# A shared overflow tile for two units of nodes, sums set instead of zeroed, unbounded scatters and 16-bit rank codes in a graph network kernel

### What is the reference?

```python
def gcn_layer(h, W, b):
    h = h @ W
    msg = h[src] * norm[:, None]
    out = jax.ops.segment_sum(msg, dst, num_segments=n)
    return out + b
...
m = m + mask * (xj @ W[r])            # typed layer, four types
out = jax.ops.segment_sum(m * edge_weight[:, None], dst, num_segments=n)
...
a_in = jax.ops.segment_sum(feat_in[src] * iw[:, None], dst, num_segments=n)
a_out = jax.ops.segment_sum(feat_out[dst] * ow[:, None], src, num_segments=n)
```

### Which lines change?

- Units are paired. A pair has 8 + 1 + 8 tiles: its two units share the ninth, so an odd unit gathers no tile of its own for the excess. The shared rows lie in a buffer of their own (two of them), and semaphores and loops go round in fours.
- The shared tile comes first in a unit's sums, and where nothing stands before it, its products set the sums; the products with zeros are gone. The column codes of a pair run from 0 to 2,047.
- The scatters of the placement stage have no bound: edges without a slot in the first round go to places of their own behind the tiles.
- The one-hot rows of the placement stage are compared with 16-bit codes; the codes of a chunk are copied together. Counts of the shared tiles go over 25 pairs instead of 49 units.

```diff
 TILES = J + 1
-CAP = TILES * P
+GROUPS, WIDE = -(-NG // 2), 2 * J + 1
+AT = GROUPS * WIDE
+RINGS = 4
 ROUNDS = 1 + -(-(EDGES - 2 * P) // P)
-R_EXTRA = NG * CAP
-SLOTS = R_EXTRA + (ROUNDS - 1) * NG * P
+R_EXTRA = AT * P
+SLOTS = R_EXTRA + (ROUNDS - 1) * GROUPS * P
...
-        self.slots = {s: sb(f"slots_{s}", [P, NG + 2, TILES, MW], I32) for s in ("fwd", "rev")}
-
-        self.gath = [[sb(f"gath_{p}_{k}", [P, D], F32) for k in range(TILES)] for p in range(2)]
+        self.slots = {s: sb(f"slots_{s}", [P, GROUPS + 2, WIDE, MW], I32) for s in ("fwd", "rev")}
+
+        self.gath = [[sb(f"gath_{p}_{k}", [P, D], F32) for k in range(J)] for p in range(2)]
+        self.share = [sb(f"gath_share{p}", [P, D], F32) for p in range(2)]
...
-                                pay[s][:, c * UN + u, :], None, bounds_check=R_EXTRA - 1,
-                                oob_is_err=False).then_inc(s_sent[i][u], 16)
+                                pay[s][:, c * UN + u, :], None).then_inc(s_sent[i][u], 16)
...
+                link(dve.tensor_scalar(fold[:, 0:NB], m.iota[0:EP, 0:NB], -2.0, 255.0, ALU.mult, ALU.add)).wait()
+                link(dve.scalar_tensor_tensor(out=raw[:, 0:NB], in0=m.iota[0:EP, 0:NB], scalar=256.0, in1=fold[:, 0:NB],
+                                              op0=ALU.is_ge, op1=ALU.mult)).wait()
+                link(dve.tensor_tensor(code[:, :], m.iota[0:EP, 0:NB], raw[:, 0:NB], ALU.add))
...
+                def keys(i, n):
+                    at = bass.ds(i * (UN * 2 * NS) + 2 * NS, n * 2 * NS)
+                    dve.tensor_copy(near[:, 0:n, :].rearrange("p u k -> p (u k)"),
+                                    key[:, :, :].rearrange("p t k -> p (t k)")[:, at]).then_inc(s_near, 1)
+                    dve.wait_ge(s_near, i + 1)
+                    dve.sem_inc(s_order, 1)
 
                 def hots(i, u, static):
                     c = i * UN + u
                     if not (static and c < RING):
                         dve.wait_ge(s_rest, c - RING + 1)
-                    for n, s in enumerate(names):
-                        dve.tensor_scalar(hot[u % RING][:, n, :], m.iota[0:EP, 0:NB], col(blk[s], c), None, ALU.is_equal)
-                    for n, s in enumerate(names):
-                        last = dve.tensor_scalar(hotc[u % RING][:, n, :], m.iota[0:EP, 0:P], col(place[s], c), None,
+                        dve.sem_inc(s_order, 1)
+                    at = key[:, 0, :] if u == 0 else near[:, u - 1, :]
+                    for n in range(NS):
+                        dve.tensor_scalar(hot[u % RING][:, n, :], code[:, :], at[:, n:n + 1], None, ALU.is_equal)
+                    for n in range(NS):
+                        last = dve.tensor_scalar(hotc[u % RING][:, n, :], code[:, 0:P], at[:, NS + n:NS + n + 1], None,
                                                  ALU.is_equal)
                     last.then_inc(s_hot, 1)
...
-                    dve.tensor_tensor(hotg[:, :, :], m.iota[0:EP, None, 0:NG].to_broadcast([EP, NS * UN, NG]),
-                                      gov8[:, :, None].to_broadcast([EP, NS * UN, NG]), ALU.is_equal).then_inc(s_hotg, 1)
+                    dve.tensor_tensor(hotg[:, :, :], m.iota[0:EP, None, 0:GROUPS].to_broadcast([EP, NS * UN, GROUPS]),
+                                      gov8[:, :, None].to_broadcast([EP, NS * UN, GROUPS]), ALU.is_equal).then_inc(s_hotg, 1)
...
+                    link(dve.tensor_tensor(put8[:, :], put8[:, :], col(aside, i * (NS * UN), NS * UN), ALU.min)).wait()
...
+class Turn(int):
+
+
+    def __new__(cls, par, ring, lap):
+        self = super().__new__(cls, par)
+        self.ring, self.lap = ring, lap
+        return self
+
+
+def turned(gp, n):
+
+    return gp * RINGS + n, Turn(n % 2, n % RINGS, gp + n // RINGS), gp * 2 + n // 2
+
+
+def slots_of_rings(eng, ahead, slot):
+
+    ahead(*turned(0, 0))
+    ahead(*turned(0, 1))
+    slot(turned(0, 0), None)
+    ahead(*turned(0, 2))
+    slot(turned(0, 1), turned(0, 0))
+    with eng.Fori(0, (NG - 5) // RINGS) as gp:
+        for n in range(2, 2 + RINGS):
+            ahead(*turned(gp, n + 1))
+            slot(turned(gp, n), turned(gp, n - 1))
+    for g in range(NG - 3, NG):
+        if g + 1 < NG:
+            ahead(*turned(0, g + 1))
+        slot(turned(0, g), turned(0, g - 1))
+    slot(None, turned(0, NG - 1))
+
+
+def rings(eng, body):
+
+    with eng.Fori(0, NG // RINGS) as gp:
+        for n in range(RINGS):
+            body(*turned(gp, n))
+    body(*turned(0, NG - 1))
+
+
+def place(par, k):
+
+    return k if par == 1 else (k - 1) % TILES
...
-        def row(par, k, at):
-            pool.indirect_dma_start(self.m.gath[par][k][:, :], None, self.table,
-                                    bass.IndirectOffsetOnAxis(ap=at, axis=0)).then_inc(self.s_gath[par][k], 16)
+        def row(rows, at, done):
+            pool.indirect_dma_start(rows[:, :], None, self.table,
+                                    bass.IndirectOffsetOnAxis(ap=at, axis=0)).then_inc(done, 16)
 
         def several(g, par, gi):
             base = pool.snap(rc * gi)
+            if par == 1:
+                pool.wait_ge(self.s_summed[0], (rc * (gi + 1) + 1) * TILES)
+                pool.sem_inc(self.s_order[0], 1)
             with pool.Fori(base, base + rc) as n:
                 pool.wait_ge(self.s_idx[par], n + 1)
                 pool.wait_ge(self.s_summed[par], (n + 1) * TILES)
                 pool.sem_inc(self.s_order[0], 1)
-                for k in range(TILES):
-                    row(par, k, self.idx[par][:, 0, k:k + 1])
+                at = place(par, 0)
+                row(self.m.share[par.ring // 2], self.idx[par][:, 0, at:at + 1], self.s_share[par.ring])
+                for k in range(J):
+                    at = place(par, k + 1)
+                    row(self.m.gath[par][k], self.idx[par][:, 0, at:at + 1], self.s_gath[par][k])
 
         with pool.If(rc < 2):
             for g in range(NG):
-                par, gi = g % 2, g // 2
-                for k in range(TILES):
-                    pool.wait_ge(self.s_summed[par], gi * TILES + k + 1)
-                    row(par, k, self.all[:, g, k, self.word:self.word + 1])
+                g, par, gi = turned(0, g)
+                pool.wait_ge(self.s_summed[par], gi * TILES + 1)
+                if par == 0:
+                    row(self.m.share[par.ring // 2], self.all[:, gi, J, self.word:self.word + 1], self.s_share[par.ring])
+                else:
+                    pool.sem_inc(self.s_share[par.ring], 16)
+                for k in range(J):
+                    pool.wait_ge(self.s_summed[par], gi * TILES + k + 2)
+                    row(self.m.gath[par][k], self.all[:, gi, par * J + place(par, k + 1), self.word:self.word + 1], self.s_gath[par][k])
         with pool.If(rc > 1):
-            pairs(pool, several)
-
-    def at(self, g):
-        return slice(g, g + 1) if isinstance(g, int) else bass.ds(g, 1)
-
-    def fill_idx(self, dve, par, g):
-
-        dve.tensor_copy(self.idx[par][:, :, :], self.all[:, self.at(g), :, self.word]).then_inc(self.s_idx[par], 1)
-
-    def fill(self, dve, par, n, g):
+            rings(pool, several)
...
     def onehots(self, dve, par, n):
 
         dve.wait_ge(self.s_slots[par], n + 1)
         for k in range(TILES):
-            c = slice(k * P, (k + 1) * P) if k < J else slice(0, GN)
-            out = self.hot[par] if k < J else self.hot_all[par]
-            node = self.val[par][:, 0, k, 0:1]
+            c = slice((k - 1) * P, k * P) if k else slice(0, GN)
+            out = self.hot[par] if k else self.hot_all[par]
+            at, codes = place(par, k), self.m.iota[:, par * GN:(par + 1) * GN]
+            node = self.val[par][:, 0, at, 0:1]
             if self.weight is None:
-                ins = dve.tensor_scalar(out[:, c], self.m.iota[:, c], node, None, ALU.is_equal)
+                ins = dve.tensor_scalar(out[:, c], codes[:, c], node, None, ALU.is_equal)
             else:
-                w = self.val[par][:, 0, k, self.words - 1:self.words]
-                ins = dve.tensor_scalar(out[:, c], self.m.iota[:, c], node, w, ALU.is_equal, ALU.mult)
+                w = self.val[par][:, 0, at, self.words - 1:self.words]
+                ins = dve.tensor_scalar(out[:, c], codes[:, c], node, w, ALU.is_equal, ALU.mult)
             ins.then_inc(self.s_hot[par], 1)
...
-    def sums(self, pe, rc, g, par, gi):
-        base = pe.snap(rc * gi)
-        agg, rows, hot, hot_all = self.agg[par], self.m.gath[par], self.hot[par], self.hot_all[par]
-
-        def add(out, w, x):
-            return pe.matmul(out, w, x, start=False, stop=True, skip_group_check=True)
-        with pe.Fori(base, base + rc) as n:
-            for k in range(TILES):
-                pe.wait_ge(self.s_gath[par][k], (n + 1) * 16)
-                pe.wait_ge(self.s_hot[par], n * TILES + k + 1)
+    def sums(self, pe, rc, g, par, gi, fresh=False):
+        base, lap = pe.snap(rc * gi), pe.snap(rc * par.lap)
```

(108 more changed lines are left out.)

73 lines of the change are left out of this document (40 added, 33 removed).

### Where does the old version spend its time?

One profiled execution on the slowest core, in us unless ns is written; L12 is line 12 of the kernel. 1 busy time (PEld: TensorE's weight loads), 2 busy tenths in 40 slices (PEclk: granted clock), 3 DMA queues, 4 the chain that ended last, 5 costly groups with the idle time before them and its releaser, 6 DMA issues. The chain is left out here.

```text
span 6644.5 us, 109508 instructions
## 1 busy us (share of the span) xinstructions
PE 5372.2 (81%) x25608; PEld 3631.2 (55%) x25729; DVE 4286.8 (65%) x15080; ACT 2904.3 (44%) x6470; POOL 4689.0 (71%) x4401
## 2 busy tenths in 40 slices
PE   6888888846799899987777999798967777776776
PEld 4555555445566555544445777565645555554554
DVE  8989888868566444446667999588843434334444
ACT  5666666568577622224442222477732323221000
POOL 4777777743677577757776777677767767776776
PEclk9999998978899999998888999899977878777777
DMA  1000000056699888867775565588844434444555
GB/s 40 3 3 3 3 3 3 3 196 256 243 363 364 330 282 310 308 251 275 276 280 188 211 218 213 214 299 298 289 134 142 140 128 140 143 142 150 181 178 158
DMA packets 355629, 1222.86 MB, mean 184 GB/s; under 512 B 102862, under 2 KB 110432, under 8 KB 329908
## 3 DMA queue, kind: packets, MB, share of 16 engines
q1 hardware_dynamic: 216724, 982.46, 40.1%
q0 software_dynamic: 138784, 239.18, 14.0%
HBM read 597.10 MB, written 623.29 MB: 184 GB/s over the span
## 5 line engine op out<-in xcount | busy, mean ns | idle before, releaser
L707 POOL DMA_INDIRECT gath<-table_a,slots_fwd x1323 | 1315.3, 994 | 494.4 <-issue 359.6
L707 POOL DMA_INDIRECT gath<-table_b,slots_fwd x882 | 913.6, 1036 | 325.5 <-issue 249.3
L707 POOL DMA_INDIRECT gath<-typed,slots_fwd x882 | 865.5, 981 | 371.3 <-issue 254.8
L276 POOL DMA_INDIRECT meta_fwd<-pay_fwd,idx x400 | 499.0, 1248 | 236.9 <-issue 170.7
L707 POOL DMA_INDIRECT gath<-table_b,slots_rev x441 | 481.4, 1092 | 167.7 <-issue 133.5
L432 ACT ACTIVATE hotw<-hotc,part_fwd 125x128 bf16<-125x128 bf16 x1200 | 394.2, 391 | 454.0 <-DVE hotc L345 453.3
L276 POOL DMA_INDIRECT meta_rev<-pay_rev,idx x400 | 489.5, 1224 | 121.9 <-issue 121.9
L453 PE MATMUL p_weights<-hot,hotw 125*128 125x392 bf16 x2400 | 475.4, 335 | 34.9 <-ACT hotw L432 14.2
L394 DVE CUSTOM_DVE_ANT_0 junk<-p_rank,hot 125x392 f32<-125x392 f32 x800 | 416.8, 557 | 93.5 <-PE p_rank L453 93.4
L802 PE MATMUL gcn_agg<-gcn_onehot,gath 128*128 128x128 f32 x1568 | 292.4, 312 | 171.4 <-DMA gath<-table_a,slots_fwd 87.6
L1796 ACT ACTIVATE gcn_h<-gcn_hb,dinv 128x128 f32<-128x128 f32 x784 | 239.8, 388 | 358.7 <-DVE gcn_hb L1772 354.5
(11 more groups left out here) (320 smaller groups left out, 13324.5 us busy)
## 6 DMA issues: line engine op xcount, KB each, us to landing
typed<-gcn_first_tab SPq DMA_DIRECT2D x49, 2048.0 KB
typed<-rgcn_first_tab SPq DMA_DIRECT2D x49, 2048.0 KB
gate_sums<-gate_out_u SPq DMA_DIRECT2D x49, 1024.0 KB
gated_u<-gate_sums SPq DMA_DIRECT2D x49, 1024.0 KB, 7.2
table_a<-dense_a SPq DMA_DIRECT2D x49, 512.0 KB, 2.7
x_state<-dense_x SPq DMA_DIRECT2D x49, 512.0 KB, 3.6
gcn_first_xt<-x_state SPq DMA_DIRECT2D x49, 512.0 KB
x_state<-gcn_first_xo SPq DMA_DIRECT2D x49, 512.0 KB
```

The costliest lines, as they stand in the source:

```text
L276: pool.indirect_dma_start(m.meta[s][:, :], bass.IndirectOffsetOnAxis(ap=idx[:, at:at + 1], axis=0), pay[s][:, c * UN + u, :], None, bounds ...
L707: pool.indirect_dma_start(self.m.gath[par][k][:, :], None, self.table, bass.IndirectOffsetOnAxis(ap=at, axis=0)).then_inc(self.s_gath[par] ...
```

### How fast was the old version?

| | before |
|---|---|
| median of 3 runs | 6647.15 us (6621.45 to 6657.61) |
| profiled execution | 6646.23 us, span 6644.5 us |
| TensorE busy | 5372.2 us (81%) |
| VectorE busy | 4286.8 us (65%) |
| ScalarE busy | 2904.3 us (44%) |
| GpSimd busy | 4689.0 us (71%), 4401 instructions |
| mean granted TensorE clock | 0.891 |

### What did the forecast say?

VectorE, with GpSimd close behind, was taken to bound placement, and GpSimd's gathers the layers, with TensorE 96% busy in the first. 6,647 - 250 - 200 = about 6,200 us, range 6,020 to 6,430.

### Did it help?

The edit cost 157.1% of the run time.

| | before | after |
|---|---|---|
| median | 6640.79 us (10 runs) | 17074.64 us (17068.28 to 17086.34, 10 runs) |
| ratio | | 2.5709, 95% interval 2.5671 to 2.5746 |
| profiled span | 6644.5 us | 17077.9 us |
| TensorE busy | 5372.2 us (81%) | 9194.6 us (54%) |
| GpSimd busy, instructions | 4689.0 us (71%), 4401 | 8868.2 us (52%), 8732 |

What follows compares the result with a forecast made beforehand.

Steps and rivals of the forecast that it cites:

- which side of the limit the pairs fall on: Shared tiles: excess estimated at 72 on average, spread 26, against 128 slots; all 50 pair totals fitting taken as likelier.
- the case, a total beyond 128 in one pair: Shared tile: one pair total over 128 makes the round count 2, every layer gathers twice; slower given 0.15.
- the two gains that were forecast: Placement stage minus 250 us from faster columns; layers minus 200 us from 192 fewer gathers.
- The price of that side: Layers with two rounds: 3,528 more gathers at 1.33 us, near 10,900 us for the kernel.
- the prediction's term for the gathers: Layers with two rounds: 3,528 more gathers at 1.33 us each.
- Placement: -250 us foretold: Placement stage: VectorE falls to about 2.4 us a column, GpSimd takes over; 2.75 to 2.8 us over 400 columns.
- The main term that was mis-sized: Placement scatters on GpSimd: 3.0 us a column if unchanged, 2.6 us if unbounded scatters fall to the gather's 1.3 us.
- The starting point: Placement stage before the change: first 1,370 us or so, VectorE about 3.4 us a column, GpSimd 3.0 us.
- the half that was assumed: Placement comparisons on VectorE: 16-bit inputs run at half the time or less, giving about 2.4 us a column.
- The passes: -200 us foretold: Layers: 24 of 441 gathers go, 192 in all at 1.33 us; 255 us if all on the path, 200 counted.

### Why was the prediction wrong?

**The main cause.** The changed kernel runs two rounds where it ran one, since one pair of units holds 153 edges of excess for the 128 slots that it now shares (before, no unit held more than 98 of 128). With the round count kept at 1, which left out 25 edges, the otherwise unchanged new kernel took 6409.39 us, against 17074.64 us with two rounds and 6640.79 us before. The second round is worth +10,665 us, all the rest of the change -236 us (6409.39 us against 6645.41 us for the kernel before in the same session). With a round count for each edge stream, so that only the one pass over the reverse stream ran two rounds, no edge was left out and the kernel took 8939.52 us.

**The step that failed: which side of the limit the pairs fall on.** The prediction named the case, a total beyond 128 in one pair, and took the other side as the likelier, with 0.15 for slower. Its own figures said otherwise. A mean of 72 with a spread of 26 puts 128 only 2.15 spreads up, where a normal curve leaves about 1.6%; with 24 full pairs in each of two streams that is 0.75 pairs expected over, slightly better than even odds of at least one. The prediction compared the limit with one pair's average, and the kernel's condition is on the largest of 48: here 153, one pair over, and with it two rounds for every unit of every pass. The counted means were 70 and 70 with spreads of 26 and 34, so the estimate of the mean was good. Nor was it bad luck with this draw: the same count over 400 other seeds of the reference's inputs finds a pair beyond 128 in 294 of them.

Had the pairs fitted, the forecast of 6,200 us would have looked better than it was: the 6409.39 us with one round lie 21 us inside the range of 6,020 to 6,430, but the two gains that were forecast, 250 and 200 us, came to 75 and 166 us.

**The price of that side was also too low: 10,900 us foretold, 17,075 measured.** It counted 3,528 more gathers at 1.33 us, the pace of a stream that never stops. Two things were left out.

First, the second round has a placement stage of its own: 800 more scatters, 1,370 us, in which GpSimd works alone. It goes through all edges again for 25 of them.

Second, the code for several rounds isn't pipelined as the code for one is. With one round a gather waits for the sum of its own tile only, two units are in flight, and a gcn pass takes 549 to 589 us for 49 units, 11 to 12 us each. With two, both rounds of a unit use the same buffers, so that the second round's gathers start only when the first is summed and the new indices are copied; in the changed kernel an odd unit's first round also waits for the even unit's last sum, since the two share a buffer. Of the four rounds of a pair, only the even unit's first starts without a wait, 0.3 us behind the gather before it. The second round of an even unit in the last pass of the changed kernel, and the start of the odd unit's first (start, us, engine, line, operation; idle before in brackets):

```profile
16001.56 0.94 POOL L784 DMA_INDIRECT gath_share<-table_a,gcn_last_idx  x1 [7.60 <-DVE gcn_last_idx L821]
...
16011.60 0.94 POOL L784 DMA_INDIRECT gath<-table_a,gcn_last_idx  x1 [0.30 <-issue]
...
16018.08 0.79 PE L893 MATMUL gcn_last_agg<-gcn_last_onehot,gath 128*128 128x128 f32 x2 [0.63 <-DMA gath<-table_a,gcn_last_idx]
...
16019.13 0.17 DVE L821 COPY gcn_last_idx<-slots_fwd 128x9 int32 x1 [16.13 <-PE gcn_last_agg L893]
...
16019.99 1.78 POOL L784 DMA_INDIRECT gath_share<-table_a,gcn_last_idx  x1 [7.45 <-issue]
```

GpSimd has waited 7.60 us for the indices of this round, is done with its nine gathers after 11.0 us, then idles 7.45 us while the last rows land and are summed. How long such waits are differs by pass. Two groups of the gated pass, as the page has them (count | busy us, mean ns | idle us before, by what ended it):

```profile
L784 POOL DMA_INDIRECT gath<-table_b,gated_idx x784 | 779.9, 995 | 238.9 <-issue 238.9
L784 POOL DMA_INDIRECT gath_share<-table_b,gated_idx x98 | 94.1, 960 | 909.4 <-DVE gated_idx L821 724.6
```

The idle time before a round's first gather is 499 us in the last pass and 909 us in the gated one, 5.1 and 9.3 us a round, and 5,322 us over the 784 rounds of all eight passes. Before, GpSimd waited 362 us in these passes, so 4,960 us are new. The gathers themselves with the 0.3 us of issue between them went from 4,573 to 8,737 us, 4,164 us more for 3,528 gathers, 1.18 us each. Both together are 9,124 us, which is the measured 9,118 us of the passes within 6 us: the prediction's term for the gathers was about right (4,692 us), and the waits, which it put at nothing, were as large again. That such waits come with a second round and not with the new order was shown by forcing an empty second round on the old kernel, whose units share nothing: 17330.26 us. With a shared buffer for each unit, so that the odd unit's wait is gone, the changed kernel took 16665.23 us, 409 us less.

The Trainium skill, "Perfetto Trace Analysis", section "DMA Instruction — SWDGE (GPSIMD)", says that the profiled end of such a DMA is the end of descriptor generation and not of the data movement. This trace agrees: a gather's row is 0.94 us, while its rows land 2.4 to 7.1 us after issue (median 4.0). A price per gather read from the row holds only where the landing is hidden by other gathers; the prediction carried it over to a code path that waits for it.

**Placement: -250 us foretold, -75 us measured** (the dense stage starts at 1,294 us instead of 1,369 us, in the kernel with one round). The prediction had the mechanism: VectorE gets faster and GpSimd takes over. The main term that was mis-sized is the scatter, expected to fall about halfway from 1.5 to 1.3 us without its bound. Its median went from 1189 to 1187 ns, its pace stayed at 1.5 us, and with 800 of them the stage is a chain of 1,205 us on GpSimd. The price was taken from gathers, which have no bound either but are another operation; that they are cheaper said nothing of the bound. The starting point was mis-sized as well: the forecast took the whole 1,370 us for 400 columns, of which the scatters span 1,284 us, 3.2 us a column. They now span 1,205 us, 3.0 us a column, where 2.75 to 2.8 was foretold; the two errors are about 86 and 90 us. VectorE, foretold to go from 3.4 to 2.4 us a column, ended its ranking 212 us earlier, which is 0.53 us a column, and most of that fell off the path.

The comparisons fell by less than the half that was assumed, in the median from 421 to 316 ns for 392 elements and from 278 to 243 ns for 128. Of this the Trainium skill, "VectorE: DVE Perf Modes", section "What auto-detection actually checks", says that a one-source operation on 32-bit data in SBUF already runs at two elements a cycle and goes to four if all of it is 16-bit. An estimate from that page, 98 and 32 cycles less at 0.96 GHz, is 102 and 33 ns; the trace has 105 and 35 ns less, so it agrees, and the rest of the duration is the same for both element types.

**The passes: -200 us foretold, -166 us measured** in the kernel with one round (4,918 to 4,751 us). 24 gathers of 1.33 us less in a pass are 32 us, and the three gcn passes gave 34, 29 and 40 us, the second typed pass 38 and the gated pass 29 us. The first two passes gave 3 and 1 us, where TensorE is busy 97 to 99%, and the reverse pass took 9 us more, for which no run shows the cause. The prediction had discounted 55 of 255 us for such passes; it was 89 us.

### What carries over to other kernels?

Where the data decide whether an expensive path runs, a change that tightens the capacity has to be judged by the largest of all the groups that share it, not by the mean, and the drawn inputs can simply be counted. A single global round count turned 25 edges in one stream into 10,665 us; a count for each stream gave back 8,135 us of it. A path that hardly ever runs is also hardly ever tuned: price it from its own waits, not from the pace of the pipelined path beside it.

### What did the runs show of the hardware that was not expected?

A bound on an indirect scatter costs nothing that the profile shows: its median is 1189 ns with the bound and 1187 ns without, and the stage's idle time booked as issue is 292.5 us with and 307.9 us without. The second-round scatters, which kept a bound and run while the other engines are all but idle, have a mean of 1189 ns too.

The longer scatters go with VectorE's work. In the kernel before, 49 of the 800 scatters overlap one of its 50 comparisons of 784 elements (0.98 us each, one for every chunk of eight columns); they take 1,651 ns on average, up to 1,777, and the other 751 take 1,209 ns. With the comparison cut to 400 elements (0.58 us), 49 overlap one and take 1,257 ns, the others 1,201 ns. That is some 19 of the 25 us by which the scatters got shorter. By what mechanism an operation of VectorE would hold up GpSimd's scatter no run here shows.

TensorE had twice the products to do in the two-round kernel and was granted less clock for them: 0.66 on average from 15,500 to 17,000 us, against 0.80 in a gcn pass of the one-round kernel, two stretches in which it was busy 56% and 76% of the time. Both are mixtures of the two levels, 1.2 and 2.4 GHz. In the first two gcn passes the mean product of 128 x 128 went from 312 ns in the kernel before to 389 ns (319 ns with one round), so the sums that the next round waits for got longer as well. That the gaps between rounds lowered the clock fits this but was not tested, and how much of the time it made was not measured by itself.

```profile
15500.00:17000.00 1500.00, 844.45 (x2966) 593.45 (x2966) 392.40 (x1437) 47.61 (x47) 826.59 (x836) 0.66 0.55 86
...
L893 PE MATMUL gcn_agg<-gcn_onehot,gath 128*128 128x128 f32 x3136 | 844.0, 389 | 759.4 <-DMA gath<-table_a,gcn_idx 382.0
```

The same products in the kernel before:

```profile
L802 PE MATMUL gcn_agg<-gcn_onehot,gath 128*128 128x128 f32 x1568 | 292.4, 312 | 171.4 <-DMA gath<-table_a,slots_fwd 87.6
```
